# Both exps of an attention step in place in PSUM, all weighing by the adjacency on VectorE, score tiles first on TensorE

### What does this kernel compute?

```python
# L0
logits = jnp.einsum('bhnd,bhmd->bhnm', q, k) / math.sqrt(Hd)
logits = logits + (2.0 * adj - 1.0)
weights = jax.nn.softmax(logits, axis=-1)
weights = weights * (0.25 + 0.75 * adj)
weights = weights / jnp.maximum(weights.sum(axis=-1, keepdims=True), 1e-06)
attended = jnp.einsum('bhnm,bhmd->bhnd', weights, v)
# L1
scores = scores + (soul_bias + jnp.log(adjacency + EPS))[:, None, :, :]
attn = jax.nn.softmax(scores, axis=-1)
out = jnp.einsum('bhij,bjhd->bihd', attn, V)
# L3
logits = logits + jnp.log(jnp.clip(adj, ADJ_MIN, None))[:, None, :, :]
attn = jax.nn.softmax(logits, axis=-1)
out = jnp.einsum('bhqk,bhkd->bhqd', attn, v)
```

### Which lines change?

The exp writes back into its own PSUM tile, and VectorE reads the tile there, multiplies it by the edge factors and writes `probs`, in two instructions of 1,024 columns, one for each tile, in the step itself instead of one step late. GpSimd's `weigh` goes. A tile of `big` now comes free when it has been weighed. TensorE makes both score tiles at the start of a step, then two score blocks for maxima, then `attend` and `sum_probs` of the step two back, then projections, and the other maxima and transposes last; VectorE takes one maximum ahead of each weighing and the others behind the second. The job `max_rows` moves from the list of the other jobs to the maxima's.

```diff
             sem(c) for c in ("neg_max_ready", "max_turned", "max_hi_ready", "max_rows_ready"))
         max_loaded = [sem(f"max_loaded{g}") for g in range(G)]
         scored, exp_done, pv_done, pv_copied = sem("scored"), sem("exp_done"), sem("pv_done"), sem("pv_copied")
-        probs_ready = [sem(f"probs_ready{t}") for t in range(3)]
+        probs_ready = [sem(f"probs_ready{t}") for t in range(2)]
         sums_out, sums_in, recip_ready, recip_out, recip_in = (
             sem(c) for c in ("sums_out", "sums_in", "recip_ready", "recip_out", "recip_in"))
         ot_ready = sem("ot_ready")
...
             if is_l1 and (g, s) == (0, QK_STEP) and not last:
                 others += [("ca", 1, 0), ("ca", 1, 1)]
             if s == STEPS - 1 and here:
-                others.append(("max_rows", nb, ng))
+                maxima.append(("max_rows", nb, ng))
             return maxima, others
 
         n_weights, n_late = WEIGHT_LOADS[name]
...
 
             def score(b, g, s, t):
                 nh, mc = s // NC, s % NC
-                tile = big_slot(exp_done, step_no(b, g, s) * 2 + t + 1)
+                n = step_no(b, g, s)
+                tile = big_slot(probs_ready[t], n + 1)
                 for j in range(2):
                     h = 2 * t + j
                     mm = pe.matmul(tile[:, j * HALF:(j + 1) * HALF], ks[g][0:k_all, h, mc * P:(mc + 1) * P],
...
                 for s in range(STEPS):
                     maxima, others = jobs_at(g, s, first, last)
                     score(b, g, s, 0)
-                    for j in maxima[0:1]:
+                    score(b, g, s, 1)
+                    for j in maxima[0:2]:
                         do_job(b, j)
-                    score(b, g, s, 1)
-                    for j in maxima[1:2]:
-                        do_job(b, j)
+                    if s >= LAG:
+                        attend(b, g, s - LAG)
+                        sum_probs(b, g, s - LAG)
                     if s == QK_STEP and not last:
                         project_qk(b + 1, g, 0)
                         project_qk(b + 1, g, 1)
                     if g == 0 and not (first or is_l0) and s in CLOSE_STEPS:
                         close_half(b - 1, CLOSE_STEPS.index(s))
-                    if s >= LAG:
-                        attend(b, g, s - LAG)
-                    for j in maxima[2:4]:
-                        do_job(b, j)
-                    if s >= LAG:
-                        sum_probs(b, g, s - LAG)
-                    for j in maxima[4:] + others:
+                    for j in maxima[2:] + others:
                         do_job(b, j)
                 attend(b, g, STEPS - 2)
                 sum_probs(b, g, STEPS - 2)
...
                 wait_from(act, pv_done, n - (P_SLOTS - 1) if s >= P_SLOTS else step_no(b, g, 0))
                 for t in range(2):
                     act.wait_ge(scored, n * 2 + t + 1)
-                    act.activation(probs[:, slot, t, :, :].rearrange("p h n -> p (h n)"), big_slot()[:, :], ACT.Exp
-                                   ).then_inc(exp_done, 1)
+                    tile = big_slot()
+                    act.activation(tile[:, :], tile[:, :], ACT.Exp).then_inc(exp_done, 1)
 
             def copy_pv(b, q):
                 n = b * 4 + q
...
             def skip_small(count):
                 nonlocal n_small
                 n_small += count
+
+            def big_slot():
+                nonlocal n_big
+                n_big += 1
+                return big[(n_big - 1) % 2]
+
+            def skip_big(count):
+                nonlocal n_big
+                n_big += count
 
             def layernorm_stats(src, mv_sem):
                 for c in range(HC):
...
                 lo, hi = split_lo[which], split_hi[which]
                 dve.tensor_tensor(lo[:, :], lo[:, :].bitcast(F32), hi[:, :].bitcast(F32), ALU.subtract).then_inc(split_ready, 1)
 
-            def weigh(b, g, s):
+            def weigh(b, g, s, t):
                 n = step_no(b, g, s)
                 nh, mc = s // NC, s % NC
                 dve.wait_ge(et_ready, et_no(b, nh, 7) + 1)
-                dve.wait_ge(exp_done, n * 2 + 2)
-                pr = probs[:, p_slot(s), 1, :, POOL_COLS:]
-                dve.tensor_tensor(pr, pr, et[:, mc, None, nh * HALF + POOL_COLS:(nh + 1) * HALF].to_broadcast(
-                    [P, 2, HALF - POOL_COLS]), ALU.mult).then_inc(probs_ready[1], 1)
+                dve.wait_ge(exp_done, n * 2 + t + 1)
+                dve.tensor_tensor(probs[:, p_slot(s), t, :, :], big_slot()[:, :].rearrange("p (h n) -> p h n", n=HALF),
+                                  et[:, mc, None, nh * HALF:(nh + 1) * HALF].to_broadcast([P, 2, HALF]), ALU.mult
+                                  ).then_inc(probs_ready[t], 1)
 
             def recip(b, q):
                 n = b * 4 + q
...
                     edge_factor(b, 1, 0)
                 for s in range(STEPS):
                     maxima, others = jobs_at(g, s, first, last)
-                    if any(j[0] == "max_rows" for j in others):
+                    if any(j[0] == "max_rows" for j in maxima):
                         negate_max(b + g, 1 - g)
-                    for j in maxima[:2]:
-                        do_job(b, j)
-                    if s > 0:
-                        weigh(b, g, s - 1)
+                    for t in range(2):
+                        for j in maxima[t:t + 1]:
+                            do_job(b, j)
+                        weigh(b, g, s, t)
+                    if s == QK_STEP and not last:
+                        skip_big(2)
+                    if g == 0 and not (first or is_l0) and s in CLOSE_STEPS:
+                        skip_big(1)
                     if s == 3 and not (first or is_l0 or g == 1):
                         recip(b - 1, 3)
                     for j in maxima[2:] + others:
...
                         recip(b, 1)
                     if s == 13:
                         recip(b, 2 * g)
-                weigh(b, g, STEPS - 1)
+                if g == 1 and not last:
+                    skip_big(2)
 
             def y_stats(b, j):
                 dve.wait_ge(y_ready, b * 2 + j + 1)
...
                 part = v_sb[:, j * HC:(j + 1) * HC, :]
                 pool.tensor_tensor(part, part, rows(bv_bc), ALU.add).then_inc(v_ready, 1)
 
-            def weigh(b, g, s):
-                n = step_no(b, g, s)
-                nh, mc = s // NC, s % NC
-                pool.wait_ge(et_ready, et_no(b, nh, 7) + 1)
-                pool.wait_ge(exp_done, n * 2 + 1)
-                pr = probs[:, p_slot(s), 0, :, :]
-                pool.tensor_tensor(pr, pr, et[:, mc, None, nh * HALF:(nh + 1) * HALF].to_broadcast([P, 2, HALF]),
-                                   ALU.mult).then_inc(probs_ready[0], 1)
-                pool.wait_ge(exp_done, n * 2 + 2)
-                pr = probs[:, p_slot(s), 1, :, 0:POOL_COLS]
-                pool.tensor_tensor(pr, pr, et[:, mc, None, nh * HALF:nh * HALF + POOL_COLS].to_broadcast([P, 2, POOL_COLS]),
-                                   ALU.mult).then_inc(probs_ready[2], 1)
-
             def normalise(b, q):
 
 
...
                 if g == 0 and is_l1:
                     edge_floor(b, 1, 0)
                 for s in range(STEPS):
-                    weigh(b, g, s)
                     if is_l1:
                         for db, nh, job in edge_jobs(g, s, last):
                             edge_floor(b + db, nh, job)
```

More of the change, by code:

```diff
@@ L30 @@
 MAX_UNITS = GH * NC * 2
-POOL_COLS = 128
 LAG = 2
@@ L944, in _ @@
         def _(dve):
-            n_small = 0
+            n_small = n_big = 0
             def small_slot():
```

### What did one profiled run look like?

The page is one execution under the profiler, slowest core; times in us unless marked ns, Lnnn a source line. Parts: engine busy times, 40 slices in busy tenths (PEclk is TensorE's granted clock), DMA queues, the critical chain, the costliest instruction groups (busy, mean ns, idle before and its releaser), DMA issues. The chain is left out here.

```text
span 6736.4 us, 82377 instructions
## 1 busy us (share of the span) xinstructions
PE 5477.8 (81%) x26368; PEld 2766.3 (41%) x26368; DVE 4572.6 (68%) x5682; ACT 2552.6 (38%) x3028; POOL 3631.6 (54%) x2045
## 2 busy tenths in 40 slices
PE   6888888888888867888888888577788888888886
PEld 3353443534344443333333333466533333333332
DVE  6756567575756527777777776365477787778784
ACT  2433334242433413434343434354333333443343
POOL 2535446273635624766666667300036766677667
PEclk7989999998989988999999999788889998999998
DMA  3112111121212012221323122232322222222220
GB/s 97 51 39 67 44 49 53 40 57 48 61 31 65 27 43 67 68 73 53 84 61 84 49 77 61 73 107 84 94 62 69 62 63 63 80 56 67 62 77 26
DMA packets 269703, 419.70 MB, mean 62 GB/s; under 512 B 63234, under 2 KB 161922, under 8 KB 269314
## 3 DMA queue, kind: packets, MB, share of 16 engines
q1 hardware_dynamic: 269314, 414.47, 22.1%
HBM read 225.59 MB, written 35.13 MB: 39 GB/s over the span
## 5 line engine op out<-in xcount | busy, mean ns | idle before, releaser
L1247 POOL TENSOR_TENSOR L_probs<-L_probs,L_edge_t 128x1024 f32<-128x1024 f32 x768 | 1952.6, 2542 | 1895.5 <-ACT L_probs L842 1895.5
L1006 DVE TENSOR_REDUCE L_max_part<-L_small 128x1 f32<-128x512 f32 x2880 | 1896.3, 683 | 1055.8 <-PE L_small L565 1049.3
L842 ACT ACTIVATE L_probs<-L_big 128x1024 f32<-128x1024 f32 x1536 | 1505.6, 1024 | 1332.0 <-PE L_big L595 1331.2
L1052 DVE TENSOR_TENSOR L_probs<-L_probs,L_edge_t 128x768 f32<-128x768 f32 x768 | 1558.7, 2031 | 169.6 <-ACT L_probs L842 169.6
L565 PE MATMUL L_small<-L_k_stack,L_q_stack 96*128 96x512 f32 (+1 forms) x2880 | 1282.6, 485 | 391.8 <-DVE L_max_part L1006 362.9
L595 PE MATMUL L_big<-L_q_stack,L_k_stack 98*128 98x512 f32 (+1 forms) x3072 | 1094.6, 451 | 46.2 <-issue 25.9
L565 PEld LDWEIGHTS L_small<-L_k_stack,L_q_stack 96*128 96x128 f32 (+1 forms) x2880 | 546.7, 201 | 1264.9 <-DVE L_max_part L1006 1029.3
L1251 POOL TENSOR_TENSOR L_probs<-L_probs,L_edge_t 128x256 f32<-128x256 f32 x768 | 949.4, 1236 | 5.5 <-ACT L_probs L842 5.0
L609 PE MATMUL L_pv<-L_probs,L_v 128*32 128x512 f32 x6144 | 870.1, 639 | 98.3 <-POOL L_probs L1251 67.6
L615 PE MATMUL L_rowsum<-L_probs,ones 128*32 128x512 f32 x6144 | 851.8, 626 | 0.0
L595 PEld LDWEIGHTS L_big<-L_q_stack,L_k_stack 98*128 98x128 f32 (+1 forms) x3072 | 585.4, 209 | 376.3 <-issue 215.8
(11 more groups left out here) (119 smaller groups left out, 4932.9 us busy)
## 6 DMA issues: line engine op xcount, KB each, us to landing
L_adj<-in_adj SPq DMA_DIRECT2D x384, 256.0 KB, 2.7
L_q_stack<-L_split_hi SPq DMA_DIRECT2D x384, 128.0 KB, 2.4
L_k_stack<-L_split_hi SPq DMA_DIRECT2D x384, 128.0 KB, 2.4
L_adj<-in_adj SPq DMA_DIRECT2D x64, 512.0 KB, 3.6
L_q_stack<-L_split_lo SPq DMA_DIRECT2D x192, 128.0 KB, 2.4
L_k_stack<-L_split_lo SPq DMA_DIRECT2D x192, 128.0 KB, 2.4
L_recip_bc<-recips_by_row SPq DMA_DIRECT2D x96, 256.0 KB
x_after_L<-L_y SPq DMA_DIRECT2D x40, 512.0 KB, 3.0
```

The lines of the kernel that those rows point to most:

```text
L842: act.activation(probs[:, slot, t, :, :].rearrange("p h n -> p (h n)"), big_slot()[:, :], ACT.Exp).then_inc(exp_done, 1)
L1006: dve.tensor_reduce(max_part[:, h * NC + c, mh:mh + 1], tile[:, :], AX.X, ALU.max).then_inc(max_taken, 1)
L1052: dve.tensor_tensor(pr, pr, et[:, mc, None, nh * HALF + POOL_COLS:(nh + 1) * HALF].to_broadcast([P, 2, HALF - POOL_COLS]), ALU.mult).then_ ...
L1247: pool.tensor_tensor(pr, pr, et[:, mc, None, nh * HALF:(nh + 1) * HALF].to_broadcast([P, 2, HALF]), ALU.mult).then_inc(probs_ready[0], 1)
```

### How fast was the old version?

| | before |
|---|---|
| time, median of 3 runs (lowest to highest) | 6748.92 us (6748.26 to 6751.24) |
| span of the profiled execution, first to last instruction | 6736.4 us |
| TensorE (PE) busy | 5477.8 us, 81% |
| VectorE (DVE) busy | 4572.6 us, 68% |
| GpSimd (POOL) busy | 3631.6 us, 54% |
| ScalarE (ACT) busy | 2552.6 us, 38% |
| mean granted clock of TensorE | 0.906 |

### What did the forecast say?

VectorE was taken to pace the 608 steps with maxima, GpSimd the 160 without. 6748.9 + 243 - 96 = 6896 us; 6890 us was predicted, range 6680 to 7050 us, chance of slower 0.67.

### What happened to the run time?

Slower: a run takes 1.4% more time than it did.

The changed kernel takes 6836.38 us (median of four runs, 6832.43 to 6842.94) against 6748.59 us: a ratio of 1.0136, 95% interval 1.0122 to 1.0151, so it is slower by 88 us. The profiled execution took 6842.94 us with a span of 6841.2 us, and the mean granted clock of TensorE fell from 0.906 to 0.883.

The account below looks back on a forecast made before the run.

Parts of the forecast that it names:

- a loss of 243 us in the steps with maxima: 608 attention steps that carry maxima: each about 0.4 us longer, 243 us lost in all.
- a gain of 96 us in the steps without: 160 attention steps without maxima: each 0.6 us shorter once GpSimd's two weighings go, 96 us gained.
- the longer weighing: VectorE, steps with maxima: two weighings of 1.21 us replace one of 2.11 us, 0.31 us more a step.
- the order of the work: Steps with maxima: in the new order VectorE waits for scores and exp, taken as 0.1 us a step.
- the step needs 5.15 us, 0.31 us more: VectorE, steps with maxima: four maxima and one weighing took 4.84 us; with both tiles weighed there, 5.15 us.
- The waits of TensorE for VectorE: Profiled attention layer: weight loads for score-maximum matmuls idled 278.5 us for untaken maxima, so VectorE was said to pace it.
- the strongest way to the other side: Steps with maxima keep their length as VectorE's other operations shorten and its idle 311.3 us closes: 6650 us; faster, chance 0.27.
- The maxima behind the second weighing: Steps with maxima: maxima three to five precede the next scores on TensorE, so VectorE waits, 0.1 us a step.
- 3.81 us before and 3.2 us after: Steps without maxima: GpSimd's two weighings set the pace before; one PSUM tile's scores, exp, weighing and signals after.

### Why the forecast's direction and size held, and its reason did not

**The sum.** 6890 us was predicted (6680 to 7050, slower) and 6836 us measured. The two halves had the right signs: a loss of 243 us in the steps with maxima, measured 159 us between the first exps of their steps; a gain of 96 us in the steps without, measured 62 us. What was said to make up the loss was wrong. The forecast counted 188 us for the longer weighing (0.31 us in each of 608 steps) and 61 us for the order of the work; the weighing moved alone lost 34 us in the steps with maxima, and what the changed kernel adds to it another 125 us. That the two add up to nearly the same is luck.

**The step that failed: "the step needs 5.15 us, 0.31 us more".** It took VectorE as the engine that paces the steps with maxima and charged its longer weighing, two times 1.21 us for one of 2.11, in full. The kernel before with all of the weighing on VectorE, and nothing else changed, took 6642.81 us, 0.9857 of before (0.9838 to 0.9876). Its weighings sum to 2,040 us against 1,560 us, yet the phases with maxima grew by 34 us (3,656 to 3,690 us between the first exps of their steps), 0.06 us for each of their 608 steps. A step there took 6.4 us before (3,656 us in 570 intervals), not 4.84. VectorE had the room: it waited 1,049 us for TensorE's score blocks before and 937 us in that run, of these some 706 and 608 us in the phases with maxima. These are its waits, before and then in that run (engine and line, what it waited for: total us, times, longest):

```profile
...
DVE L_max_part L1006 <- PE L_small L565: 1049.3, 684, 11.0
...
```

```profile
...
DVE L_max_part L1006 <- PE L_small L565: 937.0, 648, 10.0
...
```

Part of the work was also paid for by VectorE's other instructions, which no longer ran beside GpSimd's weighing: the normalisation of x fell from 1,421 to 410 ns each, the edge factors of L0 from 1,096 to 699 ns. The waits of TensorE for VectorE, on which the forecast rested, showed two engines that wait for each other in turn, and not one that is full.

On this the Trainium skill, page "SBUF — State Buffer", section "Who interferes with whom", says that a VectorE instruction with both inputs in SBUF, or in a two-port mode, and a GpSimd instruction that reads SBUF shut each other out for their whole length. The traces agree: 768 columns with both inputs in SBUF took 2.03 us in the mean beside GpSimd's weighing; 1,024 columns took 1.218 us in the median with both inputs in SBUF and no weighing on GpSimd, and 1.215 us with one input in PSUM, with almost no spread (1.20 to 1.23 us between the 5th and 95th percentile).

**The mechanism named as the strongest way to the other side** was that VectorE's shorter instructions and its idle time take up the longer weighing; 6650 us was put on it. That is nearly what moving the weighing does by itself, at 6643 us: 122 us gained in the phases without maxima and 34 us lost in those with. The changed kernel adds something that more than eats it.

**The main cause: VectorE weighs in the step itself and not one step late.** The forecast took the whole order of the work at 0.1 us a step, some 61 us. With the weighing moved alone the kernel took 6642.81 us, 0.9857 of before. VectorE's new order, added to it with the exps still in SBUF, brought 6782.60 us, 1.0058: the phases with maxima grew by 164 us. The exps in place, added to that (along with the move of the job `max_rows`, once a phase), brought 6890.75 us, 1.0229, and TensorE's new order on top, which is the changed kernel, 6836.38 us, 1.0136. Of the 2.8% between the weighing moved alone and the changed kernel, VectorE's order thus makes 2.0%, and the other two together 0.8%. They have no fixed price: TensorE's order alone, added to the weighing moved alone, cost 3.4% (1.0193), and both orders with the exps in SBUF cost 4.3% (6927.15 us, 1.0282).

In VectorE's order it is the lag that counts. With one maximum ahead of each weighing, as in the changed kernel, but the weighing one step late, the kernel took 6600.68 us, and in the step itself 6782.60 us. This pair has its exps in SBUF. The exp in place asks for the weighing in the step itself, by the code: the next step's scores need the weighed tile, so VectorE cannot take that step's maxima, which follow its scores, ahead of the weighing; no run tried a late weighing in place.

What that does is plainest where a phase begins. This is VectorE's timeline in the first step of a phase of L3 in the changed kernel, and TensorE's beside it (columns: start, duration, then the instruction, with the idle time before it and its releaser in brackets):

```profile
...
5558.77 0.69 DVE L1010 TENSOR_REDUCE L_max_part<-L_small 128x1 f32<-128x512 f32 x1 [5.71 <-PE L_small L564]
5559.38 1.22 DVE L1055 TENSOR_TENSOR L_probs<-L_big,L_edge_t 128x1024 f32<-128x1024 f32 x1
5560.52 0.68 DVE L1010 TENSOR_REDUCE L_max_part<-L_small 128x1 f32<-128x512 f32 x1
5561.11 1.22 DVE L1055 TENSOR_TENSOR L_probs<-L_big,L_edge_t 128x1024 f32<-128x1024 f32 x1
5562.24 1.28 DVE L1010 TENSOR_REDUCE L_max_part<-L_small 128x1 f32<-128x512 f32 x2
5564.21 0.69 DVE L1010 TENSOR_REDUCE L_max_part<-L_small 128x1 f32<-128x512 f32 x1 [0.69 <-PE L_small L564]
...
```

```profile
...
5558.34 0.63 PE L564 MATMUL L_small<-L_k_stack,L_q_stack 96*128 96x512 f32 x2
5559.52 0.49 PE L564 MATMUL L_small<-L_k_stack,L_q_stack 96*128 96x512 f32 x1 [0.55 <-DVE L_max_part L1010]
5561.25 0.79 PE L564 MATMUL L_small<-L_k_stack,L_q_stack 96*128 96x512 f32 x1 [1.23 <-DVE L_max_part L1010]
5561.84 1.91 PE L595 MATMUL L_big<-L_q_stack,L_k_stack 98*128 98x512 f32 x4
...
```

The second maximum (5560.52) stands behind the weighing of the same step's first tile. Its buffer comes free only then, so TensorE's fourth block starts at 5561.25 after 1.23 us of idle time, the scores of the next step, behind it, at 5561.84, and VectorE runs dry at the end of the step (0.69 us before 5564.21). No attention matmuls fill the gap, as they begin in the third step. With the weighing moved alone, in the same phase, the first step has nothing to weigh yet: VectorE takes six maxima in a row and the first two weighings behind them:

```profile
...
5392.97 4.07 DVE L1006 TENSOR_REDUCE L_max_part<-L_small 128x1 f32<-128x512 f32 x6 [3.63 <-PE L_small L565]
5396.95 2.35 DVE L1053 TENSOR_TENSOR L_probs<-L_probs,L_edge_t 128x1024 f32<-128x1024 f32 x2
5399.22 1.97 DVE L1006 TENSOR_REDUCE L_max_part<-L_small 128x1 f32<-128x512 f32 x3
...
```

The next views show three stretches of 5 us from there, the changed kernel first and then the weighing moved alone (columns: stretch, length, then the busy time of PE, PEld, DVE, ACT and POOL with their instructions, the granted clock, DMA share, GB/s):

```profile
...
5558.00:5563.00 5.00, 3.22 (x10) 2.05 (x9) 4.22 (x6) 2.20 (x4) 0.00 (x0) 0.73 0.95 261
5563.00:5568.00 5.00, 3.71 (x8) 1.96 (x8) 4.31 (x6) 1.86 (x2) 0.00 (x0) 0.50 0.83 185
5568.00:5573.00 5.00, 5.00 (x25) 2.19 (x24) 4.31 (x6) 1.93 (x2) 0.00 (x0) 0.75 0.66 171
...
```

```profile
...
5393.00:5398.00 5.00, 4.43 (x15) 2.29 (x13) 4.98 (x7) 4.04 (x5) 0.00 (x0) 1.00 0.92 247
5398.00:5403.00 5.00, 3.11 (x13) 1.04 (x12) 4.49 (x7) 2.05 (x2) 0.00 (x0) 0.74 0.85 188
5403.00:5408.00 5.00, 5.00 (x29) 1.96 (x26) 4.57 (x7) 1.94 (x2) 0.00 (x0) 0.92 0.39 111
...
```

In the first two stretches TensorE put out 18 matmuls in the changed kernel and 28 in the other. It stood idle for part of the first, and its granted clock was 0.73 and then 0.50, the level of 1.2 GHz, at which the four score matmuls at 5561.84 took 1.91 us, against 1.19 us for the first step's four at 5557.31; with the late weighing the clock was 1.00 and 0.74. The same holds over all 38 phases with maxima: in their first three steps the mean granted clock, worked out from the traces, was 0.80 before and with the weighing moved alone, 0.65 when VectorE's order is added, and 0.66 in the changed kernel. These first three steps take 592 us before, 606 us with the weighing moved alone, 720 us when VectorE's order is added, and 701 us in the changed kernel. That is 109 of the 159 us lost in these phases. How much of it is the wait and how much the clock that follows it was not separated.

On the clock the Trainium skill, page "TensorE: Matmul & The Clock Gate", section "HAM oscillation — how this bites in real kernels", tells of a matmul kernel in which gaps in TensorE's work made its clock fall, so that the work behind each gap started at the low level. These stretches agree, with 0.73, 0.50 and 0.75 of the full clock behind the idle time at the phase's start.

**The maxima behind the second weighing.** The forecast named them as what the new order costs. TensorE's order does cost where VectorE weighs late: 6642.81 to 6880.30 us. With the exps in place it repays: put back to that of before, the kernel took 6890.75 instead of 6836.38 us. In the changed kernel itself the steps behind the third of the phases with maxima took only 50 us more than before. So the place was the wrong one: of the loss in these phases, two thirds lie in their first three steps and one third behind. With the exps in SBUF TensorE's order costs with either order of VectorE (0.9857 to 1.0193 with the late weighing, 1.0058 to 1.0282 in the step itself); only with the exps in place does it gain. Why is open.

**The tile that is held.** Scores do now wait for weighings, as the waits of the changed kernel show:

```profile
...
DVE L_max_part L1010 <- PE L_small L564: 1228.6, 632, 17.2
...
PEld L_big L595 <- DVE L_probs L1055: 253.1, 379, 2.8
...
```

But freeing the tiles at the exp, in the changed kernel, made it slower, 6927.15 us. With TensorE's order of before it is the other way: 6782.60 us with the tiles freed at the exp, 6890.75 us with the exps in place. So the hold is not free, and its price hangs on TensorE's order; in the phases with maxima it costs nothing under either order (with the exps in SBUF and in place 3,854 and 3,856 us under that of before, 3,970 and 3,815 us under the new one). It is seen where there are no maxima: with both engines' orders as changed, those phases took 626 us in place and 580 us with the exps in SBUF; with TensorE's order put back, 632 and 586 us. That is where the gain of 96 us fell short: 122 us come from moving the weighing away from GpSimd (its two instructions took 3.81 us a step), and the orders (15 us) and the round of score, exp and weighing in one tile (46 us) give half of it back. The forecast put these steps at 3.81 us before and 3.2 us after. In six phases of L0 they took 5.1 us and then 4.5 us. In the last phases of L1 and L3 they took 3.6 us and kept that (54.6 to 54.4 us a phase, 54.7 to 53.6 us). GpSimd did hold these last ones up, for with the weighing moved alone they took 44.4 and 44.9 us, 3.0 us a step, and with both orders changed and the exps in SBUF 44.9 us each; the exps in place gave that back.

### What carries over to other kernels?

An engine that others wait for has no full schedule for that reason: look whether it waits for them too (here 1,049 us), and price added work by moving it alone, which here made the kernel 1.4% faster where the sum by durations said that the steps with maxima would lose more than the others gain. When a change makes a step of a pipeline wait for its own step's input instead of the last one's, look first at the beginning of each stage, where nothing else is there to fill the gap, and at the clock of the matmuls that follow; here the moved work with its lag kept was 2.2% faster than before, and without the lag 0.6% slower. And a price taken with the other parts of a change in place holds for these alone: the same order of TensorE cost 3.4% and 2.2% in two kernels and gained in a third.

### What did the runs show of the hardware that was not expected?

Taking 2,902 us of weighing from GpSimd and giving it to VectorE raised VectorE's busy time by only 234 us in the run that did nothing else (4572.6 to 4806.4 us). The exp of a tile of 128 x 1,024 took 1,007 ns when written back to PSUM and 1,024 ns when written to SBUF. A multiplication of 1,024 columns on VectorE was no dearer with one input in PSUM (1,215 ns in the median) than with both in SBUF and no weighing on GpSimd (1,218 ns).
